# Half of each routing-weight transfer issued by ACT instead of SP

### What does this kernel compute?

```python
scores = sigmoid(xt @ gate_w.T)
_, idx = top_k(scores + gate_b, 4)
w = take_along_axis(scores, idx); w = 2.5 * w / sum(w)
comb = zeros(T, 16).at[arange(T)[:, None], idx].add(w)
for e in range(16):                       # all experts for all tokens
    y += comb[:, e, None] * (silu_and_mul(xt @ w13[e].T) @ w2[e].T)
y += silu_and_mul(xt @ w13_s.T) @ w2_s.T
# state branch: dA = exp(A * Delta); Ct = shifted cumprod(dA)
# s = cumsum((dA - 1) / (A + eps) * B / (Ct + eps)); Y = (Ct * Ct * s) @ Wo.T + bo
```

### What does the change do?

Each load's transfer for partitions 64 to 127 moves from SP to ACT, on ACT's queue. ACT's order gets 17 entries `load0` to `load16`; SP's order stays as it was and issues the half for partitions 0 to 63. Each issuer waits for what SP waited for before: the stored rows, and the buffer's last reader. The semaphore that a load raises, and the count that its readers wait for, are the same.

```diff
 ACT_ORDER = """
 table1 wh1 wh0 norm1 xh0 xh1 wh3 wh2 wh5 wh8 wh6 wh4 bs0 wh7 xh2 silu0 table2 sig0 acalc0 table3 silu1 silu2
-wh9 table4 sig1 table5 routedt0 silu3 xh3 silu4 wh10 silu5 wh11 xh4 lt2 bs2 wh12 silu6 lt3 bs3 high0 high1
...
+wh9 table4 sig1 table5 routedt0 silu3 xh3 silu4 wh10 load0 silu5 wh11 xh4 load1 lt2 bs2 load2 wh12 silu6 lt3
+bs3 load3 high0 high1 silu7 routedt1 silu8 load4 high2 high3 table6 sig2 table7 load5 silu9 high4 silu10 load6
+table8 decay0 load7 table9 high5 high6 load8 silu11 silu12 silu13 silu14 silu15 high7 square0 silu16 silu17
+routedt2 high8 load9 silu18 high9 high10 silu19 high11 load10 silu20 high12 silu21 routedt3 high13 high14
+high15 load11 high16 silu22 load12 high17 high18 table10 decay1 load13 table11 silu23 silu24 load14 high19
+square1 high20 silu25 load15 high21 high22 silu26 load16 silu27 high23 silu28 silu29 silu30 high24 high25
...
+        def spread_half(eng, n, e):
+            b, j = divmod(SPREADS[n][0], PAIRS)
+            size = len(SPREADS[n])
+            eng.wait_ge(stored[b], 16)
+            if n % CB_BUFS >= CB_OWN:
+                eng.wait_ge(wl_pool, sum(kind == "wl" for kind, _ in items(POOL_ORDER)))
+                eng.wait_ge(wl_dve, sum(kind == "wl" for kind, _ in items(DVE_ORDER)))
+            if n >= CB_BUFS:
+                for i in SPREADS[n - CB_BUFS]:
+                    step = i // PAIRS * STEPS + i % PAIRS
+                    if direct(step):
+                        wait_v(eng, step)
+                    else:
+                        wait_h(eng, i)
+            half = slice(0, INTER) if e == 0 else slice(INTER, P)
+            row = e * PAIRS + j
+            rows = scratch[b:b + 1, row:row + size, :].rearrange("b q t -> b (q t)")
+            eng.dma_start(weight_slot(n)[half, 0:size * TILE],
+                          rows.to_broadcast([INTER, size * TILE])).then_inc(cb_in[n % CB_BUFS], 16)
...
                 if what == "load":
...
-                    for e, half in enumerate((slice(0, INTER), slice(INTER, P))):
-                        row = e * PAIRS + j
-                        rows = scratch[b:b + 1, row:row + size, :].rearrange("b q t -> b (q t)")
-                        sp.dma_start(weight_slot(n)[half, 0:size * TILE],
-                                     rows.to_broadcast([INTER, size * TILE])).then_inc(cb_in[n % CB_BUFS], 16)
+                    spread_half(sp, n, 0)
...
+                if what == "load":
+                    spread_half(act, n, 1)
```

### Where does the old version spend its time?

How to read it: one execution, slowest core, us unless ns; L and a number is a source line. 1 busy time by engine, 2 the same in 40 slices (tenths; PEclk the granted TensorE clock), 3 DMA queues, 4 the chain that set the end, 5 groups by cost and what they waited for, 6 DMA issues and landing times. The chain is left out here.

```text
span 104.4 us, 1685 instructions
## 1 busy us (share of the span) xinstructions
PE 92.2 (88%) x425; PEld 68.1 (65%) x425; DVE 93.1 (89%) x265; ACT 72.0 (69%) x128; POOL 55.3 (53%) x67
## 2 busy tenths in 40 slices
PE   5959897879994997869999999999999999999960
PEld 2325765746673874557886888777688787878950
DVE  0657999999978999999999999999999898999980
ACT  3165999969988899958424985499982456876400
POOL 6275397464800446019925400890899708967700
PEclk9999999999999999999999999999999999999999
DMA  2899930001289799990001692899995000020013
GB/s 65 214 341 416 419 132 3 0 0 31 90 241 234 214 243 231 243 228 16 3 0 31 192 207 79 242 232 276 239 234 137 6 0 0 0 100 3 0 71 130
DMA packets 5689, 14.46 MB, mean 139 GB/s; under 512 B 1072, under 2 KB 1712, under 8 KB 5552
## 3 DMA queue, kind: packets, MB, share of 16 engines
q1 hardware_dynamic: 5392, 14.29, 49.7%
q10 hardware_dynamic: 288, 0.08, 0.3%
HBM read 13.05 MB, written 1.31 MB: 138 GB/s over the span
## 5 line engine op out<-in xcount | busy, mean ns | idle before, releaser
L401 POOL TENSOR_TENSOR hl<-h,hh 128x512 fp32r<-128x512 f32 x17 | 21.6, 1296 | 12.2 <-ACT hh L728 6.5
L720 ACT ACTIVATE silu<-gate 128x512 f32<-128x512 f32 x32 | 18.6, 591 | 8.3 <-DVE h L448 5.3
L728 ACT ACTIVATE hh<-h 128x512 fp32r<-128x512 f32 x32 | 19.8, 628 | 6.1 <-DVE h L449 1.7
L952 PE MATMUL gate<-xh,wh 128*128 128x512 f32 (+1 forms) x37 | 15.1, 408 | 0.4 <-ACT silu L720 0.4
L952 PE MATMUL y<-hh,wh 128*128 128x512 f32 (+1 forms) x36 | 13.9, 385 | 1.7 <-DVE hl L401 1.4
L658 ACT ACT_TABLE_LOAD x11 | 14.1, 1283 | 1.8 <-PEq L1097 1.6
L953 PE MATMUL gate<-xh,wl 128*128 128x512 f32 (+1 forms) x37 | 14.4, 389 | 0.0
L957 PE MATMUL gate<-xl,wh 128*128 128x512 f32 (+1 forms) x37 | 14.4, 389 | 0.0
L952 PE MATMUL up<-xh,wh 128*128 128x512 f32 x32 | 13.0, 408 | 0.4 <-DVE v L922 0.4
L957 PE MATMUL y<-hl,wh 128*128 128x512 f32 (+1 forms) x36 | 13.2, 366 | 0.0
L953 PE MATMUL y<-hh,wl 128*128 128x512 f32 (+1 forms) x36 | 13.2, 366 | 0.0
(11 more groups left out here) (117 smaller groups left out, 194.7 us busy)
## 6 DMA issues: line engine op xcount, KB each, us to landing
cb<-scratch SPq DMA_DIRECT2D x18, 256.0 KB, 6.2
w<-scratch SPq DMA_DIRECT2D x12, 256.0 KB, 4.7
w<-weights SPq DMA_DIRECT2D x2, 512.0 KB, 6.6
xt<-x_cols SPq DMA_DIRECT2D x1, 1024.0 KB, 10.4
xr<-x_rows SPq DMA_DIRECT2D x3, 256.0 KB, 8.4
out<-xt SPq DMA_DIRECT2D x3, 256.0 KB, 2.4
w<-weights SPq DMA_DIRECT2D x1, 640.0 KB, 8.1
cb<-scratch SPq DMA_DIRECT2D x4, 128.0 KB, 3.0
```

Of the source, the lines that this page charges most:

```text
L401: return eng.tensor_tensor(hl[:, n % SPLIT_BUFS, :], hidden(n), hh[:, n % SPLIT_BUFS, :].bitcast(F32), ALU.subtract)
L720: act.activation(silu[:, n % SILU_BUFS, :], gate_ps[n % 2][:], ACT.Silu).then_inc(silu_done, 1)
L728: act.activation(hh[:, n % SPLIT_BUFS, :], hidden(n), ACT.Copy).then_inc(high_act, 1)
L952: pe.matmul(dst, wh[:, column:column + P], high, start=first, stop=False)
```

### What were the times without the change?

| | |
|---|---|
| median of 3 runs | 105.95 us (105.67 to 106.23) |
| the profiled execution | 105.91 us |
| its span in the profile | 104.4 us |
| PE (TensorE matmul) busy | 92.2 us, 88% |
| DVE (VectorE) busy | 93.1 us, 89% |
| ACT (ScalarE) busy | 72.0 us, 69% |
| POOL (GpSimd) busy | 55.3 us, 53% |
| transfers scratch to `cb`, two rows of each expert | 18 of 256 KB, median 6.2 us from issue to landing |
| transfers scratch to `w` | 12 of 256 KB, median 4.7 us |
| granted TensorE clock, mean | 0.998 |

### Faster or slower?

New time over old: 1.0071, so slower.

The kernel became slower: 107.05 us, the median of 16 runs (105.89 to 109.0), against 106.09 us of 16 runs of the kernel before on the same chips. The ratio is 1.0071, with a 95% interval of 1.0043 to 1.0098, so about 0.75 us more (0.0071 x 106.09).

The account below looks back on a forecast made before the run. From about 25 to 80 us it took compute engines and their tile handoffs as the bound, hardly weight transfers. Sum: 105.95 + 1.5 + 1.2 - 0.9 = 107.75, so 107.8 us, range 105.2 to 110.8.

Parts of the forecast that it names:

- 1.5 us early: ACT's table and SiLU work ending near 46 us: nine issues cost 5.4 us, of which 1.5 us survive ACT's idle time.
- 1.2 us late: Stretch where waits chain through ACT's table load and SiLU, then a POOL subtraction: loads 13 and 14 add 1.2 us.
- the 0.9 us that VectorE waits for transfers: VectorE's three waits for transfers into the weight buffers, whole span: about all faster delivery can directly give back, 0.9 us.
- The rival named there: On ACT, issues run beside the activation ahead, VectorE's 0.9 us goes, ending at 105.1 us; chance of faster 0.20.

Follow-up runs that it names:

- the second trace with all split: The changed kernel, all 17 loads split, run once more with no edit: 1.0069 of the time of the kernel before; the traced execution took 108.52 us.
- the one with load 2 last: Against the kernel with loads 2 to 16 split: ACT's half of load 2 moved straight ahead of load 3; 1.0127 of the time of the kernel before.
- loads 2 to 16 split, load 2 later: Against the kernel with loads 2 to 16 split: ACT's half of load 2 moved behind the next SiLU; 1.0025 of the time of the kernel before.

### Why was the prediction right in its direction alone?

The forecast was slower, 107.8 us, 1.85 us over the 105.95 it started from; measured was slower by 0.75 us. The direction and the range held, the size was more than twice too large, and the reason given was not the one that acts.

*The main cause.* The time goes in VectorE's wait for load 1, the second of the 17 loads and one of the two small ones (128 KB for each half of the partitions, where the later ones have 256). Before, one queue carried loads 0, 1 and 2 in the order of need, and VectorE waited 0.24, 0.34 and 0.28 us for them, 0.86 us in all. With two queues SP issues its half of load 2 (256 KB, from 26.84 to 28.08 us in the trace with the first nine loads split) while ACT is issuing its half of load 1 (128 KB, from 26.71 to 28.08 us). Load 1's half then lands 5.5 us after its issue and VectorE waits 1.51 us for it, 0.65 us more than the three waits before. This fits the span, which in a repeat of the change has a median of 105.7 us against 105.1. With SP's load 2 held back by one wait until ACT had issued its half, that half landed after 3.8 us, VectorE waited for no transfer, and the kernel, with all else of the change in it, took 0.9972 of the time before (0.9956 to 0.9988). In the Trainium skill, "DMA: Bandwidth & Descriptors", section "Issuing engines are not separate DMA queues", transfers started by several engines run on the same 16 transfer engines and interleave, and only the time to start them is saved. These runs agree where both are issued at once, 5.5 us beside SP's load 2 and 3.8 us without it; but in the shortest execution of the change (105.89 us), where ACT's issue took only 0.48 us and ended 0.88 us before SP's issue of load 2 did, it was 3.8 us beside load 2 as well.

*A second part, 0.28 us, lies outside the profile's span.* The device time less the span is 1.49 to 1.60 us in the kernel before and 1.75 to 1.98 us in every run of a kernel with some loads split, be it two of them or all 17, faster or slower. With the 0.65 us of the wait this makes 0.93 us, beside 0.75 by the ratio and 0.96 by the medians. No term of the forecast stands for it, and its cause is open.

*The step that failed first: ACT's 17 issues hold up its other work, 1.5 us early and 1.2 us late.* Inside the span they cost 0.4 us at most. An issue takes ACT's queue 0.45 us in the median, nearly as forecast, but it runs beside the activation or table load in flight: in the trace of the change ACT's work at 71 us, in the stretch that was to pay 1.2 us, starts 0.04 us earlier than before. The gaps marked as issue are 0.35 us at most at the first and 0.24 us at most at the second. In the two traces in which VectorE waited for no transfer it waited for ACT in its place, and the span without its start was 0.3 to 0.4 us longer than the kernel before less its waits; where a load was late, even that was hidden. With all 17 issues on ACT and SP's load 2 held back the kernel was faster than before. So the two terms, 2.7 us together, shrink to 0.4 us at most.

*The step that failed next: the 0.9 us that VectorE waits for transfers is what faster delivery can give back.* It was taken as a gain that comes with the split. It is a gain only where load 1 arrives in time, as in the shortest execution (105.89 us, no such wait); in the slower traces the same wait grew. Even with load 2 held back and no wait left, the median span fell by 0.6 us and not by 0.9, since VectorE waited 0.58 us for ACT, and of the time 0.28% was gained, 0.3 us. The prediction looked at the bytes and at who issues them, and not at the order in which the two queues deliver.

The terms missed to opposite sides, +2.7 for at most 0.4 and -0.9 for about +0.65, and the sum came nearer than either. That the direction held is luck: the terms that made it slower are nearly nothing, and what made it slower had been counted as a gain or not at all.

*The rival named there,* that issues run beside the activations and the time ends at 105.1 us, had the first half right. It had the same fault in the second.

*What stays open.* With loads 0 and 1 alone split the kernel took 0.9980 of the time before (0.9946 to 1.0014), though its trace has a wait of 1.19 us for load 1. With loads 0 and 1 whole on SP, the others split and ACT's half of load 2 moved back, first a little and then well behind it, load 1 still came late (waits of 1.65 and 0.99 us), and in the second case load 2 as well: the order of the issues alone does not foretell every wait. With one trace for each kernel it is not known how often load 1 is late in each.

### What carries over to other kernels?

Splitting transfers over two queues gives up the order of delivery that one queue had: look for the first reader, and see which later transfer on the other queue can be under way together with what it waits for. A wait for transfers that is small in the profile, 0.86 us here, is no upper bound for what a change of queues can do; here it was the place where the change was paid. An issue on a compute engine is to be priced by the gap behind it in that engine's timeline, not by its duration. And the span is to be set beside the device time: 0.28 us of this change show in no trace.

### What did the runs show of the hardware?

Issues beside compute: the issues on ACT took 0.45 us or more each and left gaps marked as issue of 0.33 to 0.35 us at the first and of 0.16 to 0.24 us at a long second one in three traces; behind the others the timelines mark none. An issue can also be recorded before work that stands ahead of it in ACT's order: load 13 stands behind a table load and an exponential that start at 69.04 and 70.33 us in the first trace of the change, and is issued at 68.06.

A long issue early in the stretch: with loads 0 to 8 split ACT's second issue (26.71 us, 1.37 us) and SP's third (26.84 us, 1.24 us) end at the same moment, 28.08 us. It comes also where SP issues nothing at that time (1.27 us with SP's load 2 held back), and before the change on SP's queue alone (1.56 us). Its cause was not looked into.

Outside the span: device time less span rose from 1.49 to 1.60 us to 1.75 to 1.98 us in every kernel that issues some loads on ACT, with 2 such issues as with 17.

The clock: in four of the eleven traces the granted clock fell for some microseconds from about 35 us on. Two of them, the second trace with all split and the one with load 2 last, from 36 to 45 us (busy time of PE, PEld, DVE, ACT, POOL with instructions, then granted clock, DMA share, GB/s):

```profile
36.00:45.00 9.00, 9.00 (x29) 7.11 (x29) 8.83 (x32) 8.47 (x13) 4.33 (x4) 0.68 0.83 205
```

```profile
36.00:45.00 9.00, 9.00 (x29) 7.07 (x29) 8.90 (x37) 8.40 (x13) 4.35 (x4) 0.69 0.81 209
```

Means of 0.68 and 0.69 say that TensorE was partly at the lower of its levels, 1.2 GHz. It had been busy 4.06 and 4.20 of the 6 us before; but it had been busy 4.92 us in another trace whose clock fell (loads 0 to 2 split), and only 3.59 us in one whose clock did not (loads 2 to 16 split, load 2 later). Nor is a cost of the lowered clock shown: less start and waits, the four spans are 79.6, 78.3, 78.2 and 78.0 us, and the first has its excess in the one slow VectorE instruction.
